# A recommendation tower on one core: a fourth wave of small tables by table lookup on TensorE, another release for gathers, and dense layers in whole-array matmuls

## The chip, the cores and the metric

One core of a Trainium2 chip runs the kernel. The metric is device time in microseconds (us), the median of the runs shown. The engines are TensorE (PE in the rows, its weight loads PEld), VectorE (DVE), ScalarE (ACT), GpSimd (POOL), and SyncE (SP), which only issues transfers.

## The reference, cut to what matters

A batch of 2048 samples has 40 categorical fields and 16 dense values. Each field has its own table with rows of 32 numbers: 1000 or 1250 rows in 20 tables, 12500 in 14, 125000 in 6. Everything is float32.

```
e = stack([tbl_f[ids[:, f]] for f in range(40)])        # (2048, 40, 32)
for each pair i < j of fields (780 of them):
    z[:, pair] = sum_de  e[:, i, d] * M[pair, d, e] * e[:, j, e]
h = concat([z, dense_ctx])                              # (2048, 796)
h = relu(h @ W_top1 + b_top1)                           # 796 -> 512
h = relu(h @ W_top2 + b_top2)                           # 512 -> 256
y = h @ W_top3                                          # 256 -> 1
```

## The kernel before, in words

The batch is cut into NB = 8 blocks of 256 samples, and each block into NS = 25 steps, 200 steps in all. The 40 fields stand in 10 groups of four; a group's embeddings lie as columns (`xcols`, 4 x 32 partitions by 256 samples), each field in the quarter of the partitions given by its number modulo 4. Fields come into `xcols` in two ways:

- **Cold fields** are gathered: GpSimd starts one indirect transfer per field and 128 samples (`gather`, line 618) into a ring of eight `rows` slots, up to four fields to a wave. TensorE transposes a wave (`turn`, one whole-array transpose per 128 samples where all four quarters are filled, line 663), and ScalarE copies it to `xcols` (line 859). In blocks 1 to 7 there are seven such waves, 28 fields and 56 gathers a block; block 0 gathers 28 fields in ten waves.
- **Hot fields** have small tables that are kept in SBUF, split in three bfloat16 parts. VectorE makes one-hot matrices from the ids (`one_hot`, line 970), one instruction for each run of neighbouring fields with the same number of rows per partition (`PER`, 8 or 10), and TensorE multiplies them with the table parts (`look_up`, line 710): for each of 8 or 10 places of a wave three parts times four fields. A wave has four fields; there are three waves. The lookups of block n + 1 mostly run in block n.

A step (`multiply`, line 736) multiplies two units of four 32 x 128 blocks of pair matrices with columns of `xcols`; operands lie in 32-row tiles of the array with all 128 columns, and a step signals twice (`s_y`), once for each pair of PSUM banks. VectorE multiplies the four banks with other columns (`products`, two instructions, lines 987 to 1001, which signal `s_prod`), and TensorE sums over 32 partitions with a selection matrix (`add_up`, line 755, outputs of 32 columns each, four side by side). Every second to fourth step a tile of 128 sums is copied out as `z`.

The dense layers of the block before are spread over the steps: `mlp` (line 781) does one or two of a block's 38 pieces a step. A piece is 128 rows of weights by 128 output columns (one column in the last layer) times 256 samples. Each of the 36 pieces of the first two layers is issued as four matmuls with 32 output columns, side by side like those of `add_up`. A float32 matmul shows as two MATMUL rows in the trace. The last block's dense layers come after the loop, as whole 128 x 128 matmuls (`tail_1`, line 790, and `tail_2`, line 799).

TensorE's order in a step is written out by hand: `multiply`, then what `items()` puts there (a `turn`, or half a `look_up`), then `add_up` and `mlp` of the step before. `items()` places turns and lookups by due steps, and `hot_steps()` places one-hots: it keeps a running account of how far VectorE is behind TensorE in units of 10 ns (a step's products cost 238, a one-hot 19 plus 6 a field; TensorE's work is 208 a step, 43 a piece, 46 a turn, 33 a place). While VectorE is behind by more than 10, a one-hot is made only in the step before its use; otherwise it is made ahead, in a ring of 16. `gather_steps()` gives each gather a step and a third of it: a third of 0 waits for the step's first pair of banks (`s_y`), the others for a product of VectorE (`s_prod`).

SyncE loads the pair matrices, the ids spread over the partitions (`spread_ids`), the dense weights (one tile a step from step 10), and the tables before step 0.

Of the kernel before, what the change touches and what calls it, by code (L numbers as in the profile page):

```python
# [26 lines left out]
P = 128  # L27
# [12 lines left out]

HOT = [(20, 21, 18, 23), (16, 25, 30, 15), (36, 33, 38, 11)]
HOT_FIELDS = [f for wave in HOT for f in wave]
HP = 125

TAB_ROWS = [(0, 112), (112, HP)]
PER = {f: 10 if f in (38, 11) else 8 for f in HOT_FIELDS}
PLACES = [max(PER[f] for f in wave) for wave in HOT]
TAB_AT = {f: sum(PER[e] for e in HOT_FIELDS[:j]) * D for j, f in enumerate(HOT_FIELDS)}
TAB = sum(PER.values()) * D
WAVE_TAB = [(TAB_AT[wave[0]], TAB_AT[wave[-1]] + PER[wave[-1]] * D) for wave in HOT]  # L50


ORDER = [5, 4, 7, 6, 3, 2, 8, 9, 0, 1]
COLD_FIRST = [[f for f in range(GF * g, GF * g + GF) if f not in HOT_FIELDS] for g in ORDER]
COLD = [[28, 17, 22, 19], [24, 29, 26, 31], [12, 13, 14, 27], [8, 9, 10, 35],
        [32, 37, 34, 39], [0, 1, 2, 3], [4, 5, 6, 7]]

ALL_HOT = tuple(range(NB))  # L60


def hot(n):

    return (0, 1, 2) if n in ALL_HOT else (0, 1)


def cold(n):
    return COLD_FIRST if n == 0 else COLD if n in ALL_HOT else COLD[:3] + [list(HOT[2])] + COLD[3:]

# [99 lines left out]
SPREAD_BY = SPREAD_AT + 3  # L170
DENSE_AT, W1_AT, W2_AT = 8, range(10, 24, 2), 23
W_DMAS = ZT + 4
# [32 lines left out]
def items():  # L205
# [77 lines left out]
def hot_slot(n, i, t):  # L283

    return hot_count(n) + sum(PLACES[k] for k in hot(n) if k < i) + t

# [90 lines left out]

def runs(fields):

    out = []  # L380
    for f in sorted(fields, key=lambda f: f % GF):
        g, q = divmod(f, GF)
        if out and out[-1][0] == g and out[-1][2] == D * q and out[-1][1] in (0, 2 * D):
            out[-1] = (g, out[-1][1], D * (q + 1))
        else:
            out.append((g, D * q, D * (q + 1)))
    return out


def tower(nc, ids, dense, tables, m_wide, w1, b1, w2, b2, w3, out):  # L390
    ctx = ExitStack()
    with ctx:
# [5 lines left out]

        with nc.sbuf_tensor("tab", [HP, TAB], F32) as tab:
# [16 lines left out]
        h1 = sb("h1", [P, H1T, BLK], F32)  # L416
        h2 = sb("h2", [P, H2T, BLK], F32)
        y = sb("y", [1, P, NB, BT], F32)

        idf = sb("idf", [P, MT, len(HOT_FIELDS)], F32)  # L420
        idh = sb("idh", [P, BT, len(HOT_FIELDS)], F16)
        eye = sb("eye", [P, P], F16)
        idt = sb("idt", [len(HOT_FIELDS), BATCH - BLK], F16)
        idb = sb("idb", [P, 2, len(HOT_FIELDS), BLK], F16)
# [84 lines left out]

        casts = [(0, 0), (1, 0), (0, 1), (1, 1), (0, 2), (1, 2), (2, 0), (2, 1), (2, 2)]  # L510
        rests = [(0, 0), (1, 0), (0, 1), (1, 1), (2, 0), (2, 1)]

        def load_tables(engine, i):
            for f in HOT[i]:
                src = tables[f].rearrange("(p t) d -> p (t d)", p=HP)
                for p0, p1 in TAB_ROWS:
                    engine.dma_start(tab[p0:p1, TAB_AT[f]:TAB_AT[f] + PER[f] * D], src[p0:p1, :]).then_inc(s_tab[i], DMA)

        @block.sync
        def _(sp):  # L520
# [27 lines left out]
            for w in range(NS):  # L548
# [31 lines left out]
        def _(pool):  # L580
# [18 lines left out]
            def gather(n, j):  # L599
# [5 lines left out]
                for i, f in enumerate(cold(n)[j]):  # L605
                    q = f % GF
# [24 lines left out]
        def _(pe):  # L631
# [24 lines left out]
            def turn(n, j):  # L656
# [3 lines left out]
                pe.wait_ge(s_rows[slot], landed(n, j))  # L660
                full = {f % GF for f in cold(n)[j]} == set(range(GF))
                for t in range(BT if full else 0):
                    last = pe.transpose(stage(at)[:, t * P:(t + 1) * P], rows[:, slot, t, :], ident[:, :])  # L663
                for t in range(0 if full else BT):
                    for f in cold(n)[j]:
                        q = f % GF
                        last = pe.matmul(stage(at)[D * q:D * (q + 1), t * P:(t + 1) * P], rows[:, slot, t, D * q:D * (q + 1)],  # L667
# [145 lines left out]
            pe.wait_ge(s_idh, 1)  # L813
            for i in range(len(HOT)):
# [5 lines left out]
            pe.wait_ge(s_spread, len(HOT))  # L820
            for n in range(NB):
# [20 lines left out]
        def _(act):  # L842
            def cast(i, part):
# [73 lines left out]
            for n in range(NB):  # L917
                for w in range(NS):
# [169 lines left out]
```

## Time and profile before

| what | value |
|---|---|
| runs shown, us | 682.3, 682.71, 684.81 |
| median, us | 682.71 |
| profiled execution, device time, us | 683.06 |
| its span, first to last instruction, us | 681.2 |
| granted TensorE clock, mean | 0.997 |
| TensorE matmul busy | 658.3 us (97%) |
| VectorE busy | 576.3 us (85%) |
| ScalarE busy | 179.9 us (26%) |
| GpSimd busy | 434.0 us (64%) |

The device time holds 1.9 us beside the span. Busy time is a union over an engine's instructions; matmuls are pipelined, so a busy TensorE may still have gaps between groups of matmuls. Those are read from start to start.

### The profile page before, as it was taken

What the parts mean: (1) busy time and instruction counts of PE and PEld (TensorE: products, weight loads), DVE (VectorE), ACT (ScalarE), POOL (GpSimd) and SP (SyncE); (2) the same over time, 40 slices, a digit from 0 to 9 for tenths busy, and PEclk for the clock granted to TensorE, in tenths of its full rate; (3) what the DMA queues carried; (4) which work ended last, traced back from release to release, by engine and by line L of the source; (5) the groups of instructions that cost most, each with busy time, mean ns of one, the idle gap of its engine ahead of it and who ended that gap; (6) DMA issues with size and microseconds to landing.
All of it is one profiled execution on the core that took longest, in us unless ns stands there. A gap on an engine that the chain in (4) does not pass through costs nothing.

```text
span 681.2 us, 25912 instructions
## 1 busy us (share of the span) xinstructions
PE 658.3 (97%) x11708; PEld 403.1 (59%) x11708; DVE 576.3 (85%) x751; ACT 179.9 (26%) x438; POOL 434.0 (64%) x462
## 2 busy tenths in 40 slices
PE   6589999999999999999999999999999999999998
PEld 5355555556555566556665566555665566555556
DVE  6779998889999999878997899988998788788870
ACT  6621223211432133212241224221342023402012
POOL 7777777777777776777667766677667776620000
PEclk9999999999999999999999999999999999999999
DMA  5233325011121110211021110211001110100000
GB/s 141 59 101 76 108 66 156 14 15 15 16 63 14 16 15 14 64 15 14 14 62 16 15 14 14 61 16 15 14 14 16 15 15 14 15 7 2 2 2 1
DMA packets 27016, 22.62 MB, mean 33 GB/s; under 512 B 11113, under 2 KB 23193, under 8 KB 26905
## 3 DMA queue, kind: packets, MB, share of 16 engines
q0 software_dynamic: 14336, 7.37, 8.1%
q1 hardware_dynamic: 11954, 13.08, 6.4%
q8 instruction: 93, 1.52, 0.9%
q10 hardware_dynamic: 616, 0.51, 0.3%
q14 instruction: 17, 0.14, 0.1%
HBM read 20.87 MB, written 0.05 MB: 31 GB/s over the span
## 4 chain that ended last, share of the span: by engine, by line
PE 88%; DVE 5%; POOL 3%; issue 2%; DMA 1%; ACT 1%; DVEq 0%; ACTq 0%
PE Y L736 30%; PE ZH L755 27%; PE ZH L781 16%; PE ZH L710 8%; POOL rows L618 3%; PE ZH L663 3%; DVE prod L1001 3%; DVE one L970 2%; PE Y L790 1%; PE Y L799 1%; PE ZH L790 0%; ACT xcols L859 0%; DMA idx<-ids 0%; DMA rows<-tbl,idx 0%; PE ZH L667 0%
## 5 line engine op out<-in xcount | busy, mean ns | idle before, releaser
L618 POOL DMA_INDIRECT rows<-tbl,idx x448 | 432.6, 966 | 166.3 <-issue 100.6
L1001 DVE TENSOR_TENSOR prod<-Y,xcols 128x1024 f32<-128x1024 f32 x336 | 395.3, 1219 | 67.4 <-PE Y L736 65.7
L736 PE MATMUL Y<-xcols,mats 32*128 32x256 f32 (+1 forms) x3712 | 234.4, 397 | 3.2 <-ACT xcols L859 3.2
L755 PE MATMUL ZH<-prod,sel 128*32 128x256 f32 x3200 | 221.0, 385 | 0.8 <-DVE prod L993 0.6
L736 PEld LDWEIGHTS Y<-xcols,mats 32*128 32x128 f32 (+1 forms) x3712 | 151.2, 170 | 87.2 <-issue 78.1
L859 ACT ACTIVATE xcols<-ZH 32x256 f32<-32x256 f32 (+3 forms) x219 | 82.5, 377 | 264.4 <-PE ZH L710 139.3
L755 PEld LDWEIGHTS ZH<-prod,sel 128*32 128x32 f32 x3200 | 90.2, 109 | 77.5 <-issue 29.2
L781 PE MATMUL ZH<-z,w_sb 128*32 128x256 f32 x1568 | 105.1, 379 | 0.0
L970 DVE TENSOR_SCALAR one<-idb,count 125x512 bf16<-125x512 f16 (+1 forms) x272 | 102.0, 429 | 2.8 <-ACT idb L869 2.7
L882 ACT ACTIVATE z<-ZH 128x256 f32<-128x256 f32 x56 | 21.5, 384 | 212.4 <-PE ZH L781 188.3
L710 PE MATMUL ZH<-one,parts 125*32 125x256 bf16 x2208 | 73.7, 274 | 2.6 <-DVE one L970 2.4
L781 PEld LDWEIGHTS ZH<-z,w_sb 128*32 128x32 f32 x1568 | 51.1, 110 | 33.5
L710 PEld LDWEIGHTS ZH<-one,parts 125*32 125x32 bf16 x2208 | 55.0, 96 | 24.2 <-DVE one L970 13.5
L781 PE MATMUL ZH<-h,w_sb 128*32 128x256 f32 (+1 forms) x476 | 43.7, 379 | 0.0
L991 DVE TENSOR_TENSOR prod<-Y,xcols 128x512 f32<-128x512 f32 x48 | 32.9, 686 | 6.0 <-PE Y L736 5.2
L993 DVE TENSOR_TENSOR prod<-Y,xcols 128x512 f32<-128x512 f32 x48 | 32.7, 681 | 0.0
L781 PEld LDWEIGHTS ZH<-h,w_sb 128*32 128x32 f32 (+1 forms) x476 | 17.7, 108 | 11.8
L663 PE MATMUL ZH<-ident,rows 128*128 128x128 f32 x102 | 22.3, 300 | 0.4 <-issue 0.4
L987 DVE TENSOR_TENSOR prod<-Y,xcols 128x1024 f32<-128x1024 f32 x16 | 18.8, 1219 | 3.5 <-PE Y L736 3.5
L663 PEld LDWEIGHTS ZH<-ident,rows 128*128 128x128 f32 x102 | 10.2, 140 | 17.8 <-issue 17.8
L875 ACT ACTIVATE xcols<-xcols 64x256 f32<-64x256 f32 x40 | 16.6, 414 | 0.8
L876 ACT ACTIVATE xcols<-xcols 64x256 f32<-64x256 f32 x40 | 16.5, 413 | 0.5
(48 smaller groups left out, 135.8 us busy)
## 6 DMA issues: line engine op xcount, KB each, us to landing
rows<-tbl,idx POOLq DMA_INDIRECT x448, 2.4
idb<-ids_turned SPq DMA_DIRECT2D x21, 256.0 KB
mats<-m_wide SPq DMA_DIRECT2D x16, 192.0 KB, 2.4
w_sb<-w SPq DMA_DIRECT2D x7, 256.0 KB
tab<-tbl SPq DMA_DIRECT2D x6, 112.0 KB
w_sb<-w SPq DMA_DIRECT2D x1, 512.0 KB
tab<-tbl ACTq DMA_DIRECT2D x4, 112.0 KB
mats<-m_wide SPq DMA_DIRECT2D x5, 64.0 KB
```

The costliest lines, as they stand in the source:

```text
L618: pool.indirect_dma_start(out=rows[:, slot, t, D * q:D * (q + 1)], out_offset=None, in_=tables[f], in_offset=bass.IndirectOffsetOnAxis(ap= ...
L663: last = pe.transpose(stage(at)[:, t * P:(t + 1) * P], rows[:, slot, t, :], ident[:, :])
L710: last = pe.matmul(stage(at)[D * q:D * (q + 1), :], parts[:, part, c:c + D], one[:, v % HOT_RING, q, :], start=t == 0 and part == 0, stop= ...
L736: last = pe.matmul(Y[p0:p1, bank, cols], mats[D * r:D * (r + 1), u * P + p0:u * P + p1], xcols[D * r:D * (r + 1), n % 2, UNITS[u][1], :], ...
L755: last = pe.matmul(Z[D * q:D * (q + 1), :], sel[:, GF * (SPAN - 1 - o):GF * (SPAN - 1 - o) + 32], prod[:, (2 * s + bank_of(k, q) // 2) % P ...
L781: last = pe.matmul(L[c:c + m, :], w[:, c:c + m], x, start=False, stop=k == MLP_STEPS[j] - 1, skip_group_check=True)
L859: last = act.activation(xcols[p0:p1, n % 2, g, :], stage(PASS[what, n, i])[p0:p1, :], ACT.Copy)
L882: act.activation(z[:, n % 2, tile, :], Z, ACT.Copy).then_inc(s_zs, 1)
L970: last = dve.tensor_scalar(one[:, v % HOT_RING, q0:q1, :], idb[0:HP, n % 2, GF * i + q0:GF * i + q1, :], count[per][:, t:t + 1], None, ALU ...
L991: dve.tensor_tensor(prod[:, half, :, 0:BLK], Y[:, pair:pair + 2, 0:BLK], xcols[:, n % 2, G:G + 1, :].to_broadcast([P, 2, BLK]), ALU.mult)
L993: dve.tensor_tensor(prod[:, half, :, BLK:BANK], Y[:, pair:pair + 2, BLK:BANK], xcols[:, n % 2, g:m + 1:m - g, :], ALU.mult).then_inc(s_pro ...
L1001: dve.tensor_tensor(prod[:, half, :, :].rearrange("p b (u c) -> p b u c", c=BLK), Y[:, pair:pair + 2, :].rearrange("p b (u c) -> p b u c", ...
```

## The change

Five things are done together.

1. A fourth hot wave (12, 13, 26, 37) is looked up in blocks 1 to 7; block 0 keeps three. Its tables have 10, 8, 10 and 10 rows per partition, so a place takes three one-hot instructions (two for the last two places). The fields leave the cold waves, which become six with 24 fields, 48 gathers a block. Fields 37 and 39 pass through another quarter (`MOVED`) and are copied back by ScalarE. The order of waves for blocks 1 to 7 is 0, 1, 3, 2, and a next block's lookups open at steps 12, 15, 18, 21 (before: 15, 18, 21; in block 0 8, 12, 16, 20, before 8, 12, 16).
2. The tables of the fourth wave are loaded at step 4 of block 0 into space that later holds weights; three casts on ScalarE (steps 6 to 8) and two subtractions on VectorE (steps 6 and 7) split them. SyncE waits for the casts before the first tile of W1, and the weights start a step later.
3. Ids are turned and spread for 16 fields in place of 12.
4. A gather waits for one of the two `s_y` signals of its step, never for a product; the planned spacing is 0.53 of a step in place of 0.43.
5. `mlp` issues each piece as one matmul with all its output columns.

```diff
-HOT = [(20, 21, 18, 23), (16, 25, 30, 15), (36, 33, 38, 11)]
+HOT = [(20, 21, 18, 23), (16, 25, 30, 15), (36, 33, 38, 11), (12, 13, 26, 37)]
+FIRST_HOT = 3
...
-PER = {f: 10 if f in (38, 11) else 8 for f in HOT_FIELDS}
+PER = {f: 10 if f in (38, 11, 12, 26, 37) else 8 for f in HOT_FIELDS}
...
-COLD = [[28, 17, 22, 19], [24, 29, 26, 31], [12, 13, 14, 27], [8, 9, 10, 35],
-        [32, 37, 34, 39], [0, 1, 2, 3], [4, 5, 6, 7]]
+COLD = [[28, 17, 22, 19], [24, 29, 14, 31], [8, 9, 10, 27], [32, 39, 34, 35], [0, 1, 2, 3], [4, 5, 6, 7]]
+MOVED = {37: 3, 39: 1}
...
 def hot(n):
-    return (0, 1, 2) if n in ALL_HOT else (0, 1)
+    return tuple(range(FIRST_HOT)) if n == 0 else (0, 1, 3, 2)
...
-DENSE_AT, W1_AT, W2_AT = 8, range(10, 24, 2), 23
+LATE_TAB_AT, LATE_CASTS = 4, (6, 7, 8)
+DENSE_AT, W1_AT, W2_AT = 9, range(11, 25, 2), 24
...
-LANDED, PER_STEP = 10, 2.4
-GATHER_EVERY, LANDS_IN = 0.43, 2.5
+LANDED, PER_STEP = 10, 2.05
+GATHER_EVERY, LANDS_IN = 0.53, 2.5
...
-            return w >= 8 + 4 * which[1] if n == 0 else w >= 15 + 3 * which[1]
+            rank = hot(which[0]).index(which[1])
+            return w >= 8 + 4 * rank if n == 0 else w >= 12 + 3 * rank
...
+                if w == LATE_TAB_AT:
+                    load_tables(sp, FIRST_HOT)
                 if w in W1_AT:
                     t = W1_AT.index(w)
+                    if t == 0:
+                        sp.wait_ge(s_cast, len(casts))
...
                         if start >= 0:
-                            step, third = divmod(int(3 * start), 3)
-                            if third == 0:
-                                pool.wait_ge(s_y, 2 * step + 1)
-                            else:
-                                pool.wait_ge(s_prod, 2 * step + third)
+                            pool.wait_ge(s_y, int(2 * start) + 1)
...
                     w, x = piece(n, j, k)
-                    for c in range(0, w.shape[1], D):
-                        m = min(D, w.shape[1])
-                        last = pe.matmul(L[c:c + m, :], w[:, c:c + m], x, start=False, stop=k == MLP_STEPS[j] - 1,
-                                         skip_group_check=True)
+                    last = pe.matmul(L[0:w.shape[1], :], w, x, start=False, stop=k == MLP_STEPS[j] - 1,
+                                     skip_group_check=True)
...
+                    if n == 0 and w in LATE_CASTS:
+                        cast(*casts[9 + LATE_CASTS.index(w)])
...
+                    if n == 0 and w in LATE_CASTS[:2]:
+                        rest(*rests[6 + LATE_CASTS.index(w)])
```

## Rows read from the trace of the kernel before

**Rows 1.** Busy time by engine: block 0 from step 8, blocks 1, 3, 7.

```profile
core 0: us, PE busy (x) PEld busy (x) DVE busy (x) ACT busy (x) POOL busy (x), PEclk, DMA share, GB/s
...
55.61:107.25 51.64, 49.40 (x890) 28.65 (x890) 50.05 (x69) 12.01 (x31) 39.15 (x42) 1.00 0.37 94
107.25:188.83 81.58, 80.62 (x1474) 47.98 (x1470) 71.86 (x92) 19.68 (x51) 62.08 (x65) 1.00 0.17 35
...
268.79:348.64 79.85, 79.66 (x1478) 48.39 (x1474) 70.61 (x91) 20.64 (x53) 56.25 (x59) 1.00 0.13 25
...
588.87:660.10 71.23, 70.32 (x1172) 40.11 (x1169) 60.40 (x58) 11.89 (x30) 9.21 (x10) 1.00 0.03 5
```

**Rows 2.** Who waited for whom, whole span: us in total, times, longest.

```profile
DVE prod L1001 <- PE Y L736: 65.7, 128, 3.4
...
PE ZH L667 <- DMA rows<-tbl,idx: 3.4, 2, 3.0
```

**Rows 3.** Timeline of TensorE in block 3: start, duration, merged matmuls.

```profile
283.76 1.16 PE L736 MATMUL Y<-xcols,mats 32*128 32x256 f32 x16
284.85 0.44 PE L663 MATMUL ZH<-ident,rows 128*128 128x128 f32 x2
285.21 1.07 PE L755 MATMUL ZH<-prod,sel 128*32 128x256 f32 x16
...
287.08 1.16 PE L736 MATMUL Y<-xcols,mats 32*128 32x256 f32 x16
...
289.05 1.05 PE L781 MATMUL ZH<-z,w_sb 128*32 128x256 f32 x16
290.03 1.16 PE L736 MATMUL Y<-xcols,mats 32*128 32x256 f32 x16
...
293.35 1.16 PE L736 MATMUL Y<-xcols,mats 32*128 32x256 f32 x16
...
295.88 1.16 PE L736 MATMUL Y<-xcols,mats 32*128 32x256 f32 x16
```

**Rows 4.** Timeline of the tail: whole-array matmuls behind 32-column ones.

```profile
663.85 0.59 PE L781 MATMUL ZH<-h,w_sb 128*1 128x256 f32 x2
...
664.37 0.48 PE L790 MATMUL Y<-z,w_sb 128*128 128x256 f32 x1
...
664.69 0.38 PE L790 MATMUL Y<-z,w_sb 128*128 128x256 f32 x1
...
667.71 4.70 PE L790 MATMUL Y<-z,w_sb 128*128 128x256 f32 x21
672.25 0.59 PE L790 MATMUL ZH<-z,w_sb 128*128 128x256 f32 x2
```

**Rows 5.** Timeline of TensorE in block 2: a step with a lookup half.

```profile
255.12 1.16 PE L736 MATMUL Y<-xcols,mats 32*128 32x256 f32 x16
256.21 1.82 PE L710 MATMUL ZH<-one,parts 125*32 125x256 bf16 x60
...
259.25 1.16 PE L736 MATMUL Y<-xcols,mats 32*128 32x256 f32 x16
```

**Rows 6.** Instruction groups by form: busy us, mean ns | idle before.

```profile
L618 POOL DMA_INDIRECT rows<-tbl,idx x448 | 432.6, 966 | 166.3 <-issue 100.6 <-DVE prod L1001 36.6 <-PE Y L736 19.8
...
L970 DVE TENSOR_SCALAR one<-idb,count 125x1024 bf16<-125x1024 f16 x128 | 57.7, 492 | 2.8 <-ACT idb L869 2.7
...
L790 PEld LDWEIGHTS Y<-z,w_sb 128*128 128x128 f32 x42 | 7.9, 190 | 1.5 <-issue 0.4
...
L956 DVE TENSOR_TENSOR tab<-tab,parts 125x1152 f32<-125x1152 f32 x2 | 2.7, 1348 | 0.6 <-ACT parts L849 0.6
```

**Rows 7.** Timeline of VectorE in block 1: ten one-hots of two fields.

```profile
173.60 3.30 DVE L970 TENSOR_SCALAR one<-idb,count 125x512 bf16<-125x512 f16 x10
```

**Rows 8.** Timeline of TensorE in block 1: two steps that hold that lookup.

```profile
173.78 1.16 PE L736 MATMUL Y<-xcols,mats 32*128 32x256 f32 x16
...
183.43 1.16 PE L736 MATMUL Y<-xcols,mats 32*128 32x256 f32 x16
```

More of the change, by code:

```diff
@@ L45 @@
 TAB_ROWS = [(0, 112), (112, HP)]
-PER = {f: 10 if f in (38, 11) else 8 for f in HOT_FIELDS}
+FIRST_FIELDS = HOT_FIELDS[:GF * FIRST_HOT]
+PER = {f: 10 if f in (38, 11, 12, 26, 37) else 8 for f in HOT_FIELDS}
 PLACES = [max(PER[f] for f in wave) for wave in HOT]
@@ L49, with quarter @@
 TAB = sum(PER.values()) * D
+FIRST_TAB = sum(PER[f] for f in FIRST_FIELDS) * D
 WAVE_TAB = [(TAB_AT[wave[0]], TAB_AT[wave[-1]] + PER[wave[-1]] * D) for wave in HOT]
 ORDER = [5, 4, 7, 6, 3, 2, 8, 9, 0, 1]
-COLD_FIRST = [[f for f in range(GF * g, GF * g + GF) if f not in HOT_FIELDS] for g in ORDER]
-COLD = [[28, 17, 22, 19], [24, 29, 26, 31], [12, 13, 14, 27], [8, 9, 10, 35],
-        [32, 37, 34, 39], [0, 1, 2, 3], [4, 5, 6, 7]]
-ALL_HOT = tuple(range(NB))
+COLD_FIRST = [[f for f in range(GF * g, GF * g + GF) if f not in FIRST_FIELDS] for g in ORDER]
+COLD = [[28, 17, 22, 19], [24, 29, 14, 31], [8, 9, 10, 27], [32, 39, 34, 35], [0, 1, 2, 3], [4, 5, 6, 7]]
+MOVED = {37: 3, 39: 1}
+def quarter(f, n):
+    return MOVED.get(f, f % GF) if n > 0 else f % GF
 def hot(n):
-    return (0, 1, 2) if n in ALL_HOT else (0, 1)
+    return tuple(range(FIRST_HOT)) if n == 0 else (0, 1, 3, 2)
 def cold(n):
-    return COLD_FIRST if n == 0 else COLD if n in ALL_HOT else COLD[:3] + [list(HOT[2])] + COLD[3:]
+    return COLD_FIRST if n == 0 else COLD
 def plan():
@@ L283, in hot_slot @@
 def hot_slot(n, i, t):
-    return hot_count(n) + sum(PLACES[k] for k in hot(n) if k < i) + t
+    return hot_count(n) + sum(PLACES[k] for k in hot(n)[:hot(n).index(i)]) + t
 def hot_count(n):
@@ L375, in gather_steps, with runs @@
     return at
-def runs(fields):
+def runs(fields, n):
     out = []
-    for f in sorted(fields, key=lambda f: f % GF):
+    for f in sorted(fields, key=lambda f: quarter(f, n)):
         g, q = divmod(f, GF)
-        if out and out[-1][0] == g and out[-1][2] == D * q and out[-1][1] in (0, 2 * D):
-            out[-1] = (g, out[-1][1], D * (q + 1))
+        r = quarter(f, n)
+        if q == r and out and out[-1][0] == g and out[-1][3] == D * q and out[-1][1] == out[-1][2] and out[-1][1] in (0, 2 * D):
+            out[-1] = (g, out[-1][1], out[-1][2], D * (q + 1), D * (r + 1))
         else:
-            out.append((g, D * q, D * (q + 1)))
+            out.append((g, D * q, D * r, D * (q + 1), D * (r + 1)))
     return out
@@ L397, in sem @@
             return ctx.enter_context(nc.semaphore(name))
-        with nc.sbuf_tensor("tab", [HP, TAB], F32) as tab:
+        with nc.sbuf_tensor("tab", [HP, FIRST_TAB], F32) as tab:
             pass
@@ L404, in tower @@
         mats = sb("mats", [P, NU * P], F32)
+        with nc.sbuf_tensor("late_tab", [HP, TAB - FIRST_TAB], F32) as late_tab:
+            pass
         w1_sb = sb("w1_sb", [P, ZT, HID1], F32)
@@ L417, in tower @@
         h2 = sb("h2", [P, H2T, BLK], F32)
+        with nc.sbuf_tensor("idf", [P, MT, len(HOT_FIELDS)], F32) as idf, \
+                nc.sbuf_tensor("idt", [len(HOT_FIELDS), BATCH - BLK], F16) as idt:
+            pass
         y = sb("y", [1, P, NB, BT], F32)
-        idf = sb("idf", [P, MT, len(HOT_FIELDS)], F32)
-        idh = sb("idh", [P, BT, len(HOT_FIELDS)], F16)
+        idh = sb("idh", [P, BT, len(FIRST_FIELDS)], F16)
         eye = sb("eye", [P, P], F16)
-        idt = sb("idt", [len(HOT_FIELDS), BATCH - BLK], F16)
         idb = sb("idb", [P, 2, len(HOT_FIELDS), BLK], F16)
@@ L507, in landed, with table @@
             return sum(BT * len(cold(a)[b]) * DMA for a, b in waves[k % RING:k + 1:RING])
-        casts = [(0, 0), (1, 0), (0, 1), (1, 1), (0, 2), (1, 2), (2, 0), (2, 1), (2, 2)]
-        rests = [(0, 0), (1, 0), (0, 1), (1, 1), (2, 0), (2, 1)]
+        casts = [(0, 0), (1, 0), (0, 1), (1, 1), (0, 2), (1, 2), (2, 0), (2, 1), (2, 2), (3, 0), (3, 1), (3, 2)]
+        rests = [(0, 0), (1, 0), (0, 1), (1, 1), (2, 0), (2, 1), (3, 0), (3, 1)]
+        def table(i):
+            c0, c1 = WAVE_TAB[i]
+            return tab[:, c0:c1] if i < FIRST_HOT else late_tab[:, c0 - FIRST_TAB:c1 - FIRST_TAB]
         def load_tables(engine, i):
@@ L516, in load_tables @@
                 for p0, p1 in TAB_ROWS:
-                    engine.dma_start(tab[p0:p1, TAB_AT[f]:TAB_AT[f] + PER[f] * D], src[p0:p1, :]).then_inc(s_tab[i], DMA)
+                    c = TAB_AT[f] - WAVE_TAB[i][0]
+                    engine.dma_start(table(i)[p0:p1, c:c + PER[f] * D], src[p0:p1, :]).then_inc(s_tab[i], DMA)
         @block.sync
@@ L605, in gather @@
                 for i, f in enumerate(cold(n)[j]):
-                    q = f % GF
+                    q = quarter(f, n)
                     for t in range(BT):
@@ L660, in turn @@
                 pe.wait_ge(s_rows[slot], landed(n, j))
-                full = {f % GF for f in cold(n)[j]} == set(range(GF))
+                full = {quarter(f, n) for f in cold(n)[j]} == set(range(GF))
                 for t in range(BT if full else 0):
@@ L665, in turn @@
                     for f in cold(n)[j]:
-                        q = f % GF
+                        q = quarter(f, n)
                         last = pe.matmul(stage(at)[D * q:D * (q + 1), t * P:(t + 1) * P], rows[:, slot, t, D * q:D * (q + 1)],
@@ L700, in look_up @@
                     pe.wait_ge(s_free, at)
-                    if n == 0:
-                        pe.wait_ge(s_cast, len(casts))
+                    if (n, i) in ((0, 2), (1, 3)):
+                        pe.wait_ge(s_cast, casts.index((i, 2)) + 1)
                 for t in places(i, half):
@@ L813, in _ @@
             pe.wait_ge(s_idh, 1)
-            for i in range(len(HOT)):
+            for i in range(FIRST_HOT):
                 widen(i)
@@ L819, in _ @@
                 fill(*what)
-            pe.wait_ge(s_spread, len(HOT))
+            pe.wait_ge(s_spread, FIRST_HOT)
             for n in range(NB):
@@ L848, in cast @@
                 c0, c1 = WAVE_TAB[i]
-                act.activation(parts[:, part, c0:c1], tab[:, c0:c1], ACT.Copy).then_inc(s_cast, 1)
+                act.activation(parts[:, part, c0:c1], table(i), ACT.Copy).then_inc(s_cast, 1)
             def save_cols(what, n, i):
@@ L857, in save_cols @@
                     act.wait_ge(s_prod, 2 * (n - 1) * NS)
-                for g, p0, p1 in runs(HOT[i] if what == "hot" else cold(n)[i]):
-                    last = act.activation(xcols[p0:p1, n % 2, g, :], stage(PASS[what, n, i])[p0:p1, :], ACT.Copy)
+                for g, p0, r0, p1, r1 in runs(HOT[i] if what == "hot" else cold(n)[i], n):
+                    last = act.activation(xcols[p0:p1, n % 2, g, :], stage(PASS[what, n, i])[r0:r1, :], ACT.Copy)
                 last.then_inc(s_free, 1)
@@ L902, in _ @@
             load_tables(act, 1)
-            for i in range(len(HOT)):
+            for i in range(FIRST_HOT):
                 spread(i)
@@ L943, in ids_fp16 @@
             def ids_fp16():
-                for j, f in enumerate(HOT_FIELDS):
+                for j, f in enumerate(FIRST_FIELDS):
                     last = dve.tensor_copy(idh[:, :, j:j + 1], idx[:, 0:BT, f:f + 1])
@@ L955, in rest @@
                 dve.wait_ge(s_cast, casts.index((i, part)) + 1)
-                dve.tensor_tensor(tab[:, c0:c1], tab[:, c0:c1], parts[:, part, c0:c1], ALU.subtract).then_inc(s_rest, 1)
+                dve.tensor_tensor(table(i), table(i), parts[:, part, c0:c1], ALU.subtract).then_inc(s_rest, 1)
             def one_hot(v):
```

## The prediction

> **What bounds the kernel now.** First the table of stretches [rows 1]. In block 3 (blocks 1 to 6 are alike, block 1 at 81.58 a little longer) TensorE is busy 79.66 of 79.85 us; VectorE has 9.2 us free and GpSimd 23.6. In block 0 from step 8 on VectorE is the fuller one, 50.05 of 51.64 us, with TensorE at 49.40. Then the list of waits [rows 2]: over the whole span TensorE waits 3.4 us for gathered rows, while VectorE waits 65.7 us for TensorE's `multiply`. So from block 1 on work added to TensorE is paid in full; in block 0 it is work added to VectorE; an indirect transfer saved is worth nothing as long as TensorE doesn't wait for rows. The granted clock is 1.00 in these stretches, the 2.4 GHz level, and TensorE gets no idler.
>
> Third, the timeline of TensorE's steps, read from start to start [rows 3]. A step with one dense piece takes 295.88 - 293.35 = 2.53 us, one with two 2.95, one with two and a turn 3.32. A piece is worth 0.42, a turn 0.37.
>
> **Dense pieces as whole-array matmuls.** In the tail 21 whole-array passes run from 667.71 to 672.25, 0.216 us each [rows 4]. A float32 matmul is two of them, 0.432. Four matmuls of 32 columns side by side cost 0.42. Nothing is gained in the piece itself; the array is simply filled in another way.
>
> What is lost is between the groups. Two pieces, four rounds of 0.216, take 289.05 to 290.03, 0.98 instead of 0.86 [rows 3]: 0.12 us pass before the row tiles of `multiply` start. Today `add_up` and `mlp` lie in one mode of the array, 32 output columns, and there is no seam between them. With the change the dense piece has a mode of its own, and every step has one seam more. The tail holds this very seam: two 32-column passes start at 663.85, so by 0.216 each a third would start at 664.28; the whole-array one starts at 664.37, and the one behind it 0.32 later instead of 0.216 [rows 4]. Together 664.69 - 663.85 - 3 x 0.216 = 0.19 us. Bounds from the nearest other seams: 0.15 below (a turn costs 0.37 for two passes of half the columns, 0.22, and puts one whole-array group between two modes), 0.23 above (the eight matmuls of `multiply`, 283.76 to 284.85, take 1.09 for four rounds of 0.216) [rows 3]. I take 0.19, the same pair of modes. The seam behind the piece, whole array to row tiles, replaces the one from 32 columns to row tiles; no row shows it, and I take it as equal. Whole-array pieces occur in 24 of 25 steps (the last layer has one output column and stays), for the dense layers of seven blocks: 168 x 0.19 = 32 us (25 to 39). Everything on TensorE queues behind a seam, so no other engine covers it.
>
> A sentence on the loads, apart from the sum: each whole-array pass has a weight load of 190 ns [rows 6], and it lies under the pass before, since 21 passes need 0.216 each [rows 4]. The Trainium skill, "TensorE: Matmul & The Clock Gate", Part 3, "The mechanism", says that a load overlaps matmuls in flight only when its row group differs, which a whole-array load's never does; here the trace disagrees. What the kernel would take if every load showed is the third rival.
>
> **The fourth wave.** A step with five places of a lookup takes 259.25 - 255.12 = 4.13 us [rows 5], 1.60 more than 2.53 [rows 3]: 0.32 a place. (Block 7, which looks nothing up, is 79.85 - 71.23 = 8.6 us shorter than block 3 [rows 1], and 26 places by 0.32 are 8.3.) Ten places are 3.2 us. Blocks 1 to 6 hold the lookups of blocks 2 to 7: 6 x 3.2 = 19.2 us on TensorE. One turn fewer in each of seven blocks: 7 x 0.37 = 2.6 us back [rows 3]. The 56 gathers that go (8 in each of 7 blocks) save GpSimd 54 us at 966 ns [rows 6], which nobody waits for [rows 2]: nothing. Evictions by ScalarE change by a copy here and there, and ScalarE has three quarters of block 3 free [rows 1]: nothing, unless a copy comes late to the one bank through which all turns and lookups go.
>
> VectorE's part: a one-hot of four fields takes 492 ns [rows 6], ten of two fields 3.30 us [rows 7], 0.33 each, so about 0.08 a field and, as an estimate from these, 0.25 for one field. The new wave needs two single ones and a pair for eight places (0.83 each) and one and a pair for two (0.58): 7.8 us a block. In blocks 3 to 6 this fits: VectorE has 9.2 us free [rows 1], and TensorE's longer block adds 24 x 0.19 + 3.2 - 0.4 = 7.4.
>
> **Block 0** has no such room: 1.6 us free of 51.64 [rows 1]. To it come the 7.8 us of one-hots for block 1 and two subtractions over 1216 columns, about 1.4 each by 1.348 for 1152 [rows 6]: 10.6. Less a little idle time I take 10 us. Below, 5, if the subtractions and some one-hots fall into the waits ahead of step 8; above, 16, if the new lookups' 3.2 us come one after the other with their one-hots and the tables land late, so that ScalarE's casts hold up its evictions, and VectorE's subtraction the products behind it. The later weights cost nothing: SyncE waits for casts made five or more steps earlier than W1 is needed, and the first piece runs in block 1.
>
> **Late one-hots.** Worked by the constants in the code, `hot_steps()` today ends block 0 with VectorE 728 behind: from step 6 on 19 steps by 238 - 208 = 30, and 1246 of one-hots, less 5 turns by 46 and 26 places by 33. It needs block 1's first twelve steps to pay this off. The new wave adds 8 x 81 + 2 x 56 = 760 and gives 330 of TensorE's work: some 1160, of which about 400 are left at step 12 of block 1. So the lookups of block 1 get each one-hot just a step ahead. Today this happens to one wave: its two steps take 183.43 - 173.78 = 9.65 us [rows 8] instead of 2 x 4.13 [rows 5], 1.4 lost. That wave has 18 one-hots of 0.33, 5.9 us; the new one 7.8, 1.9 more; two seams of 0.19 give 0.4 back to each. So 2.9 + 1.0 = 3.9 lost in a block planned late. By the same constants a block pays back some 330 (25 steps by 35 with their pieces, 6 turns by 46, 36 places by 33, less 2006 of one-hots): late in block 1 (2.5 more than today), block 2 (3.9), half of block 3 (2): 8 us. Below, nothing (real steps are longer than planned, which VectorE gains); above, 22, if blocks 2 to 6 all lose 3.9.
>
> **The release of gathers** by `s_y` in place of `s_prod` lets some start up to a product earlier, at half-step grain. It costs and gains nothing while rows arrive ahead; at most the 3.4 us [rows 2] come back. Spreading 16 ids instead of 12 is hidden the same way, by transfers that land steps ahead.
>
> **Sum.** 32 + 19.2 - 2.6 + 10 + 8 = 66.6 us onto the profiled execution's own 683.06 (its span of 681.2 and 1.9 around it): 749.7. The median of the runs lies 0.35 below that execution, so 749 us. All bounds together: 25 + 19.2 - 2.6 + 5 = 46.6, so 729; 39 + 19.2 - 2.6 + 16 + 22 = 93.6, so 776.
>
> **Rivals.**
> *The seam behind a whole-array piece is free*, since both modes use all 128 columns, and pays for the new one (or the pieces are still issued in 32 columns, which line 790's 128*128 rows speak against [rows 4]). Then 32 falls away: 717 us. Against it: row tiles to the turn's whole array, the same pair the other way round, pays (the 1.09 above [rows 3]). A sentence apart: by the Trainium skill, "TensorEngine Tiling (Array Packing)", Key Properties, any change of tiling mode drains TensorE, which leaves 749; no run here shows this pair. Chance 0.08.
> *VectorE becomes the bound.* One-hots late in every block: 2 more in block 3 and 3.9 in blocks 4 to 6, 13.7 more: 763. For it: 7.8 us go into 9.2 free; against it the 7.4 that TensorE's own growth gives. Chance 0.12.
> *Every weight load shows.* 36 pieces x 7 blocks x 2 loads x 0.19 = 96 us, of which 168 x 0.10 are in the seams: 79 more, 828. The first step would decide; rows 4 speak against it. Chance 0.02.
> *Faster: gathers set the pace.* Place: the `turn` that waits for `rows`. Price: 0.966 us and 166.3 / 448 = 0.37 of idle time each [rows 6]; 56 fewer are 75 us, and TensorE's new work would fall into its waits: 683 - 75 = 608. It decides once TensorE's waits for rows exceed the 66.6 us added; they are 3.4 [rows 2]. Chance 0.02.
>
> **How the numbers follow.** The forecast itself has 0.74, its own terms spreading it over 736 to 768; the rivals hold 0.24, and 0.02 stay for something unseen that cancels. The range 730 to 770 leaves out the first, third and fourth rival and the far ends of the rest, about 0.2. About half a per cent is what a measurement of this kernel can tell from no change: faster 0.02, within it 0.02, slower 0.96.
>
> **What would show it.** Dense pieces as 128*128 rows at 0.216 a pass; a step with one piece and no item at 2.72 instead of 2.53, with two 3.14. Blocks 4 to 6 at about 87 us. Block 0 some 10 us longer, with VectorE over 95% busy from step 8. TensorE waits for `one` in blocks 1 and 2, and lookups of ten places with gaps there. GpSimd 392 gathers. The prediction is wrong if the plain step stays at 2.53 (first rival), or if steps without lookups are longer than 3.2 by waits for `prod`.

## The result, and the profile after

The changed kernel takes 759.38 us (median of 9 runs, 755.35 to 761.33) against 683.77 (10 runs): 1.110 times, 95% interval 1.108 to 1.113, and 749 was forecast. Its profiled execution took 758.94 us with a span of 757.1, 75.9 us over the span before; 66.6 were forecast. One execution of the kernel before, run beside e5 to e8, was in a slower state (752.85 us at a granted clock of 0.846) and is left out of every median here.

First the stretches, by the starts of the blocks (block 0 from step 8, then blocks 1 to 6), as in [rows 1]:

```profile
core 0: us, PE busy (x) PEld busy (x) DVE busy (x) ACT busy (x) POOL busy (x), PEclk, DMA share, GB/s
58.24:119.95 61.71, 54.86 (x1004) 31.73 (x1005) 60.24 (x101) 14.74 (x35) 44.72 (x45) 1.00 0.29 73
119.95:210.14 90.19, 89.07 (x1366) 52.48 (x1367) 75.78 (x119) 19.81 (x52) 48.63 (x49) 1.00 0.17 40
210.14:301.10 90.96, 89.53 (x1372) 52.66 (x1371) 75.90 (x119) 20.64 (x54) 47.32 (x49) 1.00 0.10 23
301.10:391.38 90.28, 89.20 (x1372) 52.77 (x1371) 75.77 (x118) 21.44 (x55) 47.11 (x49) 1.00 0.11 23
391.38:481.55 90.17, 89.24 (x1373) 52.99 (x1372) 77.02 (x120) 21.41 (x55) 46.25 (x49) 1.00 0.12 23
481.55:570.93 89.38, 88.40 (x1372) 53.09 (x1371) 75.74 (x118) 21.59 (x56) 46.77 (x49) 1.00 0.11 23
570.93:659.85 88.92, 88.22 (x1371) 53.32 (x1370) 76.55 (x119) 20.75 (x53) 46.30 (x48) 1.00 0.08 11
```

Block 3 went from 79.85 to 90.28 us, and the six blocks 1 to 6 together from 481.6 to 539.9, 58.3 more. Block 0 grew from 84.9 (22.39 to 107.25) to 97.6 (22.38 to 119.95), 12.7 more, with VectorE still the fuller engine there: 60.24 of 61.71. From block 7 on to the end 92.3 became 97.3. GpSimd's busy time in block 3 fell from 56.25 of 79.85 us to 47.11 of 90.28, and no other engine gained by it.

The timeline of TensorE in block 4 shows the seam, to set beside [rows 3]:

```profile
404.52 1.16 PE L753 MATMUL Y<-xcols,mats 32*128 32x256 f32 x16
405.61 1.07 PE L772 MATMUL ZH<-prod,sel 128*32 128x256 f32 x16
406.61 0.70 PE L796 MATMUL ZH<-z,w_sb 128*128 128x256 f32 x2
407.24 1.16 PE L753 MATMUL Y<-xcols,mats 32*128 32x256 f32 x16
...
410.50 1.16 PE L753 MATMUL Y<-xcols,mats 32*128 32x256 f32 x16
...
412.59 1.13 PE L796 MATMUL ZH<-z,w_sb 128*128 128x256 f32 x4
413.65 1.16 PE L753 MATMUL Y<-xcols,mats 32*128 32x256 f32 x16
```

A step with one piece takes 407.24 - 404.52 = 2.72 us (2.53 before), one with two 413.65 - 410.50 = 3.15 (2.95). The two passes of the piece of 406.61, each by itself, and the last round of a piece in block 3 of the kernel before:

```profile
406.61 0.48 PE L796 MATMUL ZH<-z,w_sb 128*128 128x256 f32 x1
...
406.93 0.38 PE L796 MATMUL ZH<-z,w_sb 128*128 128x256 f32 x1
```

```profile
295.55 0.40 PE L781 MATMUL ZH<-z,w_sb 128*32 128x256 f32 x4
```

The added 0.2 lies ahead of the piece and in its first pass, as in the tail [rows 4]. `add_up` (eight float32 matmuls, four rounds of 0.216, 0.86) takes 1.00 up to the piece's start, where it took 0.89 (294.44 to 295.33) before, and the second pass starts 0.32 behind the first instead of 0.216. Nothing is added behind the piece: from its last pass to the next step pass 407.24 - 406.93 = 0.31 us, and 295.88 - 295.55 = 0.33 before.

The list of waits has what the steps don't explain: us in total, times, longest. First the changed kernel, then the one before.

```profile
PEld ZH L727 <- DVE one L987: 33.8, 103, 0.9
...
PE ZH L727 <- DVE one L987: 7.8, 23, 1.8
...
PE ZH L684 <- DMA rows<-tbl,idx: 4.5, 2, 3.7
```

```profile
PEld ZH L710 <- DVE one L970: 13.5, 42, 0.7
...
PE ZH L710 <- DVE one L970: 2.4, 9, 0.5
```

TensorE's lookups, weight loads and matmuls together, wait 41.6 us for one-hots instead of 15.9, in every block that holds lookups (0 to 6). Block 2 shows how, first VectorE, then TensorE, in the steps that hold the new wave:

```profile
277.94 3.51 DVE L987 TENSOR_SCALAR one<-idb,count 125x256 bf16<-125x256 f16 x15
281.37 2.35 DVE L1018 TENSOR_TENSOR prod<-Y,xcols 128x1024 f32<-128x1024 f32 x2
283.63 2.96 DVE L987 TENSOR_SCALAR one<-idb,count 125x256 bf16<-125x256 f16 x13
```

```profile
277.58 1.16 PE L753 MATMUL Y<-xcols,mats 32*128 32x256 f32 x16
278.90 1.08 PE L727 MATMUL ZH<-one,parts 125*32 125x256 bf16 x24 [0.16 <-DVE one L987]
280.20 1.82 PE L727 MATMUL ZH<-one,parts 125*32 125x256 bf16 x36 [0.22 <-DVE one L987]
...
283.44 1.16 PE L753 MATMUL Y<-xcols,mats 32*128 32x256 f32 x16
...
288.58 1.16 PE L753 MATMUL Y<-xcols,mats 32*128 32x256 f32 x16
```

A merged row shows the shape of its first instruction; 10 of these 28 make two fields. All 15 instructions for the first five places run while those places are being multiplied. The step takes 5.86 us and the next 5.14, where 2.72 and five places by 0.32 make 4.32. The 28 instructions took 6.5 us, not the 7.8 estimated.

### The profile page after: what moved, and what is told of

Read it like the earlier page. It is cut to its first block, busy times and chain, and to the rows that moved or that the text cites. A ratio compares the mean times of both kernels' runs of the same rounds, so it can differ in the third digit from the quotient of the medians.

```text
span 757.1 us, 24612 instructions
## 1 busy us (share of the span) xinstructions
PE 725.4 (96%) x10980; PEld 436.7 (58%) x10980; DVE 617.6 (82%) x953; ACT 184.1 (24%) x441; POOL 390.1 (52%) x406
## 3 DMA queue, kind: packets, MB, share of 16 engines
q8 instruction: 87, 1.43, 0.8%
## 4 chain that ended last, share of the span: by engine, by line
PE 78%; DVE 11%; POOL 4%; issue 3%; ACT 2%; DMA 1%; ACTq 0%; DVEq 0%
PE Y L753 24%; PE ZH L772 22%; PE ZH L796 18%; PE ZH L727 10%; DVE prod L1018 5%; DVE one L987 5%; POOL rows L635 4%; PE ZH L680 2%; ACT xcols L874 1%; PE Y L805 1%; DMA rows<-tbl,idx 1%; PE Y L814 1%; PE ZH L805 0%; DVE late_tab L973 0%; DMA idx<-ids 0%
## 5 line engine op out<-in xcount | busy, mean ns | idle before, releaser
L635 POOL DMA_INDIRECT rows<-tbl,idx x392 | 388.6, 991 | 299.7 <-PE Y L753 209.4
L987 DVE TENSOR_SCALAR one<-idb,count 125x512 bf16<-125x512 f16 (+2 forms) x468 | 142.7, 374 | 2.8 <-ACT idb L884 2.7
L772 PEld LDWEIGHTS ZH<-prod,sel 128*32 128x32 f32 x3200 | 92.5, 109 | 75.4 <-issue 33.0
L727 PE MATMUL ZH<-one,parts 125*32 125x256 bf16 x3006 | 108.8, 274 | 10.0 <-DVE one L987 7.8
L796 PE MATMUL ZH<-z,w_sb 128*128 128x256 f32 x392 | 114.5, 409 | 0.0
L727 PEld LDWEIGHTS ZH<-one,parts 125*32 125x32 bf16 x3006 | 70.1, 96 | 52.6 <-DVE one L987 33.8
L796 PEld LDWEIGHTS ZH<-z,w_sb 128*128 128x128 f32 x392 | 65.2, 189 | 50.5 <-issue 46.1
L796 PE MATMUL ZH<-h,w_sb 128*128 128x256 f32 (+1 forms) x140 | 46.3, 421 | 0.0
L1008 DVE TENSOR_TENSOR prod<-Y,xcols 128x512 f32<-128x512 f32 x48 | 32.9, 686 | 16.0 <-PE Y L753 16.0
L796 PEld LDWEIGHTS ZH<-h,w_sb 128*128 128x128 f32 (+1 forms) x140 | 19.0, 167 | 24.9 <-issue 23.1
L680 PE MATMUL ZH<-ident,rows 128*128 128x128 f32 x88 | 19.3, 300 | 0.0
```

What stands on the lines that cost most here:

```text
L635: pool.indirect_dma_start(out=rows[:, slot, t, D * q:D * (q + 1)], out_offset=None, in_=tables[f], in_offset=bass.IndirectOffsetOnAxis(ap= ...
L727: last = pe.matmul(stage(at)[D * q:D * (q + 1), :], parts[:, part, c:c + D], one[:, v % HOT_RING, q, :], start=t == 0 and part == 0, stop= ...
L772: last = pe.matmul(Z[D * q:D * (q + 1), :], sel[:, GF * (SPAN - 1 - o):GF * (SPAN - 1 - o) + 32], prod[:, (2 * s + bank_of(k, q) // 2) % P ...
L796: last = pe.matmul(L[0:w.shape[1], :], w, x, start=False, stop=k == MLP_STEPS[j] - 1, skip_group_check=True)
L987: last = dve.tensor_scalar(one[:, v % HOT_RING, q0:q1, :], idb[0:HP, n % 2, GF * i + q0:GF * i + q1, :], count[per][:, t:t + 1], None, ALU ...
L1008: dve.tensor_tensor(prod[:, half, :, 0:BLK], Y[:, pair:pair + 2, 0:BLK], xcols[:, n % 2, G:G + 1, :].to_broadcast([P, 2, BLK]), ALU.mult)
```

## The experiments

Medians, and beside each the median of the kernel before that was run along with it. Six start from the changed kernel, four from the one before.

| run | us | before |
|---|---|---|
| e1, pieces back in 32 columns | 731.13 | 683.37 |
| e2, only the pieces changed | 716.29 | 683.37 |
| e3, only the release changed | 683.64 | 683.37 |
| e4, two one-hot instructions a place | 744.86 | 683.37 |
| e5, account as measured | 747.20 | 684.09 |
| e6, tables two steps later | 756.10 | 684.09 |
| e7, two hot waves from block 4 | 671.44 | 684.09 |
| e8, one-hots ahead | 748.32 | 684.09 |
| e9, the edits of e1, e4 and e6 together | 713.32 | 683.54 |
| e10, two hot waves from block 3 | 677.23 | 683.54 |

**The seam (e1, e2).** e2 puts the new `mlp` into the kernel before; e1 puts the old one into the changed kernel:

```diff
-                    last = pe.matmul(L[0:w.shape[1], :], w, x, start=False, stop=k == MLP_STEPS[j] - 1,
-                                     skip_group_check=True)
+                    for c in range(0, w.shape[1], D):
+                        m = min(D, w.shape[1])
+                        last = pe.matmul(L[c:c + m, :], w[:, c:c + m], x, start=False, stop=k == MLP_STEPS[j] - 1,
+                                         skip_group_check=True)
```

> The kernel before with only the dense pieces as whole-array matmuls. Seam theory: 33 us more than before, 717 us, every step with whole pieces 0.20 longer, nothing else moved. If the cost came from the fourth wave's mixing with them and not from the seam: under 700.

> The changed kernel with its dense pieces again as four matmuls of 32 columns. Seam theory (one more change of mode in each of 168 steps, 0.197 us each): 33 us less than the changed kernel, 726 us, and a step with one piece and no item at 2.53 instead of 2.72. Rival (VectorE holds the lookup steps, so that the seams partly hide behind it): the lookup steps' stalls grow by up to 0.2 in each of 8 steps of blocks 1 to 6, and 726 to 736 us come out. If the seam were free: 759.

e2 measured 32.9 us over before, for 168 steps 0.196 each. Its timeline in block 3 has the step of 2.72 without any fourth wave:

```profile
291.84 1.16 PE L736 MATMUL Y<-xcols,mats 32*128 32x256 f32 x16
...
293.93 0.70 PE L779 MATMUL ZH<-z,w_sb 128*128 128x256 f32 x2
294.56 1.16 PE L736 MATMUL Y<-xcols,mats 32*128 32x256 f32 x16
```

Blocks 2 to 6 of e2 are 4.7 us longer each than before, which is 24 times 0.197. Block 1, where one-hots are late in the kernel before too, is 3.5 longer.

e1 takes away 28.2 of the 759.4, not 33: the rival of that run holds. Where VectorE is late, a seam is time that it gets for nothing, and without the seam TensorE waits for one-hots instead. The waits of the lookups for `one` grow from 41.6 (33.8 + 7.8) to 45.6 us in that run:

```profile
PEld ZH L727 <- DVE one L989: 37.4, 110, 0.8
...
PE ZH L727 <- DVE one L989: 8.2, 21, 1.8
```

**The release (e3).** The kernel before, with the changed kernel's wait:

```diff
-                            step, third = divmod(int(3 * start), 3)
-                            if third == 0:
-                                pool.wait_ge(s_y, 2 * step + 1)
-                            else:
-                                pool.wait_ge(s_prod, 2 * step + third)
+                            pool.wait_ge(s_y, int(2 * start) + 1)
```

> The kernel before with only the gathers' release changed to the pairs of banks (planned spacing left at 0.43). My theory: TensorE waits only 3.4 us for rows, so within 1.5 us of before, 684. Rival (starts a product earlier bring rows forward in block 0): up to 3 us less.

Ratio 1.0002, interval 0.9993 to 1.0012: no change that these runs could tell. The planned spacing of 0.53 was not tried alone.

**Late one-hots (e4, e5, e8).** Three ways to have them earlier or cheaper in the changed kernel. e4 exchanges two fields, so that a place takes two instructions:

```diff
-HOT = [..., (12, 13, 26, 37)]
+HOT = [..., (13, 12, 26, 37)]
-MOVED = {37: 3, 39: 1}
+MOVED = {13: 0, 12: 1, 37: 3, 39: 1}
```

> The changed kernel with fields 13 and 12 exchanged in the fourth wave, so that the three fields with ten rows lie side by side and a place takes two one-hot instructions instead of three. Theory that VectorE's work in the lookup steps makes the stalls of 1.7 to 3.8 us a block: 1.7 us of VectorE's work less in each of 7 blocks, 748 to 753. Theory that only the plan's account (which holds one-hots back) makes them: the account sinks by 112 units a block too, so block 2 and 3 gain, 4 to 6 don't: 754 to 758.

e5 leaves the instructions and counts TensorE's steps as they are; e8 leaves the counts and raises the limit:

```diff
-UNITS_SUMS, LAYER, MODE, TURNED, PLACE = 197, 43, 11, 46, 33
+UNITS_SUMS, LAYER, MODE, TURNED, PLACE = 197, 43, 11, 37, 32
+SEAM = 20
...
-        work += LAYER * len(mlp_part(w - 1 if w > 0 else NS - 1)[1])
+        work += LAYER * len(mlp_part(w - 1 if w > 0 else NS - 1)[1]) + (SEAM if w > 0 else 0)
```

```diff
-PRODUCTS, ONE_HOT, ONE_QUARTER, LATE = 238, 19, 6, 10
+PRODUCTS, ONE_HOT, ONE_QUARTER, LATE = 238, 19, 6, 250
```

> The changed kernel, but the account by which one-hots are placed counts TensorE's work as measured: 20 units for the seam, 37 a turn, 32 a place. It then has VectorE caught up at the end of block 1, and from block 2 on a part of the one-hots is made ahead. Theory that late planning makes the stalls of blocks 2 to 6 (13.0 us in all): most of them go, 747 to 752. Theory that VectorE's own work in the lookup steps makes them (three instructions a place): they stay within 4 us, 755 to 759.

> The changed kernel with the account's limit raised from 10 to 250 units, so that one-hots are made ahead as soon as a slot is free even where VectorE is counted 2.5 us behind. Late-planning theory: the stalls of blocks 1 to 6 fall from 16.8 us to under 8, about 750. Capacity theory: they move to other steps (products come late instead), 757 to 762.

e5 took 747.20 and e8 748.32, 12.2 and 11.1 us less than the changed kernel with every instruction still there: most of the loss is late planning, not VectorE's capacity. In e5 the first of the two steps in block 2 has no gap:

```profile
276.89 1.16 PE L754 MATMUL Y<-xcols,mats 32*128 32x256 f32 x16
277.98 1.82 PE L728 MATMUL ZH<-one,parts 125*32 125x256 bf16 x60
...
281.22 1.16 PE L754 MATMUL Y<-xcols,mats 32*128 32x256 f32 x16
...
285.56 1.16 PE L754 MATMUL Y<-xcols,mats 32*128 32x256 f32 x16
```

Both steps take 4.33 and 4.34 us, the sum of their parts. e4, at 744.86, is 14.5 below, beyond either theory's figures: it takes work from VectorE and from the account at once, and it gains in blocks 4 to 6 too. The lengths of the blocks in the profiled executions, from start to start, say where each run gains:

| block | before | changed | e4 | e5 | e8 |
|---|---|---|---|---|---|
| 0 | 84.9 | 97.6 | 96.8 | 96.9 | 99.3 |
| 1 | 81.6 | 90.2 | 88.9 | 90.2 | 90.1 |
| 2 | 80.0 | 91.0 | 88.0 | 88.4 | 88.9 |
| 3 | 79.9 | 90.3 | 88.0 | 88.0 | 88.0 |
| 4 | 80.2 | 90.2 | 87.7 | 87.7 | 87.7 |
| 5 | 79.9 | 89.4 | 88.3 | 88.3 | 88.3 |
| 6 | 80.2 | 88.9 | 87.5 | 87.5 | 87.5 |
| 7 to the end | 92.3 | 97.3 | 97.3 | 97.3 | 97.3 |

Three different cures end at the same lengths from block 4 on, with three one-hot instructions a place or two. So in the changed kernel the plan was still late there, by 2.5, 1.1 and 1.4 us. The three runs don't add up, since they cure the same waits. e8 makes block 0 longer: with one-hots made earlier a product comes late there, and `multiply` waits 1.9 us for it.

**The tables in block 0 (e6).**

```diff
-LATE_TAB_AT, LATE_CASTS = 4, (6, 7, 8)
+LATE_TAB_AT, LATE_CASTS = 6, (9, 10, 11)
```

> The changed kernel with the fourth wave's tables loaded at step 6 instead of 4 and cast at steps 9 to 11 instead of 6 to 8. Theory that the load of 0.6 MB holds back gathered rows at step 5 (a turn waits 3.7 us there) and its subtractions the one-hots of step 8: block 0 gets 2 to 5 us shorter, 754 to 757. Theory that block 0's growth is VectorE's added work alone: no change, 758 to 760.

756.10, 3.3 us less; in the profiled executions block 0 is 2.8 shorter (94.7 instead of 97.6). In the changed kernel SyncE starts the eight table transfers from 41.86 to 45.35, and the turn of step 5 then waits for rows. TensorE around it, and busy time with the granted clock (the last figure but two):

```profile
50.16 0.86 PE L684 MATMUL ZH<-ident,rows 128*32 128x128 f32 x9 [3.66 <-DMA rows<-tbl,idx]
...
50.98 1.96 PE L772 MATMUL ZH<-prod,sel 128*32 128x256 f32 x15
```

```profile
46.00:50.00 4.00, 0.50 (x10) 0.20 (x4) 1.13 (x1) 1.50 (x4) 3.08 (x4) 1.00 0.81 171
50.00:54.00 4.00, 3.84 (x44) 2.54 (x44) 0.00 (x0) 1.60 (x2) 3.08 (x4) 0.57 0.15 19
```

The transfer engines are 0.81 busy while the turn waits. Besides the wait, the clock falls to 0.57 in the 4 us behind it, mostly the 1.2 GHz level, and 15 matmuls of `add_up` take 1.96 us. In e6 the turn waits 1.92 us, the clock of these 4 us is 1.00, and the same 15 take 1.07:

```profile
48.83 0.53 PE L684 MATMUL ZH<-ident,rows 128*32 128x128 f32 x9 [1.92 <-DMA rows<-tbl,idx]
...
49.27 1.07 PE L772 MATMUL ZH<-prod,sel 128*32 128x256 f32 x15
```

How much of the gain is due to this is not shown. The edit also moves the two subtractions (1.42 us each), which in the changed kernel stand on VectorE ahead of the one-hots of step 8: that step takes 6.38 us there and 3.48 in e6, which is 5.6 ahead at step 9 and, with the subtractions done later, 2.8 at the end of the block. And in e1, with the tables at step 4, the same turn waits for ScalarE's copy (1.63) and not for rows, yet block 0 is 97.1 us long. Block 0 also differs between executions that do the same work in it. Here it is before, in e2 (which changes nothing in it), in the changed kernel and in e6:

```profile
22.39:107.25 84.86, 75.20 (x1344) 44.95 (x1344) 74.93 (x107) 22.81 (x54) 64.24 (x68) 0.98 0.36 91
```

```profile
22.38:109.02 86.64, 78.25 (x1346) 46.45 (x1346) 75.11 (x107) 22.78 (x54) 66.00 (x68) 0.92 0.34 90
```

```profile
22.38:119.95 97.57, 83.00 (x1458) 49.20 (x1459) 85.13 (x139) 26.80 (x59) 72.04 (x73) 0.95 0.34 84
```

```profile
22.40:117.14 94.74, 81.43 (x1459) 48.17 (x1459) 84.91 (x139) 26.79 (x59) 70.81 (x73) 0.98 0.34 87
```

The same work took 84.9 us at a mean granted clock of 0.98 and 86.6 at 0.92, and the changed kernel's 97.6 were at 0.95, e6's 94.7 at 0.98. Of the 2.8 us a part can be the clock; the 3.3 of the medians don't rest on one execution.

**What is left (e9).** e1, e4 and e6 together:

> The changed kernel with three of its costs taken out: pieces in 32 columns, two one-hot instructions a place, tables two steps later. What is left is the fourth wave itself and the release. If the costs add up: before plus 19.4 of lookups, less 2.6 of turns, plus 8 to 11 in block 0, plus 2 to 5 of late one-hots: 711 to 717. If the causes overlap (the same wait counted twice): over 720.

713.32 us, 29.8 over before. Block 0 gives 8.4 of it (93.3 instead of 84.9), lookups less turns are counted at 16.8, and the rest, some 5, is left for late one-hots. The fourth wave doesn't pay even with these three costs taken out.

**The other way (e7, e10).** If a wave of lookups, less the turn that it saves, costs TensorE 2.9 us a block and gathers are free, fewer hot waves must be faster. The kernel before can do that with one constant; the fields of the third wave are then gathered in the blocks left out:

```diff
-ALL_HOT = tuple(range(NB))
+ALL_HOT = tuple(range(4))
```

> The kernel before, taken the other way: blocks 4 to 7 have only two hot waves, the third is gathered there as an eighth cold wave (32 gathers more in all). If a hot wave costs TensorE 3.2 us a block and a turn 0.37, and gathers cost nothing while GpSimd keeps ahead: 4 x 2.9 = 11.5 us less than before, 672. Rival (GpSimd is then the bound, 64 gathers a block at 1.25 us make 80 us): 680 to 690, with TensorE waiting for rows in blocks 5 to 7.

671.44 us, ratio 0.981 (0.978 to 0.985): faster than both kernels, and 0.6 from the figure expected. Blocks 2 and 3 of it, the second holding lookups of two waves (blocks 4 and 5 take 76.83 and 76.63 us):

```profile
189.76:269.72 79.96, 79.96 (x1481) 48.56 (x1477) 76.37 (x103) 22.13 (x57) 60.86 (x63) 1.00 0.12 26
269.72:346.34 76.62, 76.43 (x1372) 45.28 (x1368) 67.56 (x77) 19.11 (x49) 58.08 (x61) 1.00 0.14 26
```

GpSimd starts 61 or 62 gathers in 76.7 us, one every 1.25. e10 asks it for eight more (`range(3)`):

> The kernel before with only two hot waves from block 3 on, one block more than in the run before. TensorE alone: 2.9 us less than that run, 668.5. GpSimd, which was already at 64 gathers in 80 us there, has eight more to do: if it is now the bound, TensorE waits for rows and 671 to 678 come out.

677.23 us (0.990, 0.988 to 0.992), slower than e7. GpSimd's gathers follow each other without a wait for another engine ("issue" is time in which the profile shows none):

```profile
515.02 0.94 POOL L618 DMA_INDIRECT rows<-tbl,idx  x1 [0.30 <-issue]
516.27 0.94 POOL L618 DMA_INDIRECT rows<-tbl,idx  x1 [0.30 <-issue]
```

Block 6 is 82.18 us long, and its step 7, from 521.24, shows the new bound:

```profile
524.98 0.41 PE L663 MATMUL ZH<-ident,rows 128*128 128x128 f32 x2 [2.58 <-DMA rows<-tbl,idx]
525.31 1.74 PE L755 MATMUL ZH<-prod,sel 128*32 128x256 f32 x16
```

Here the place that the fourth rival of the prediction named, a turn that waits for rows, costs time in a kernel that has only 40 gathers more than the one before. TensorE waits 2.58 us, and the clock falls behind the wait: 16 matmuls of `add_up` take 1.74 us instead of 1.07, and the granted clock of the 4 us behind it is 0.57 (the last figure but two again).

```profile
521.00:525.00 4.00, 1.43 (x25) 0.81 (x17) 3.18 (x3) 0.00 (x0) 2.83 (x3) 1.00 0.09 12
525.00:529.00 4.00, 4.00 (x38) 1.89 (x42) 0.00 (x0) 1.50 (x4) 3.08 (x4) 0.57 0.11 16
```

## Why the prediction was right, by its steps

The sum was 9.3 us short on the profiled execution (75.9 measured, 66.6 forecast), and its range, 730 to 770, held. Block 0, blocks 1 to 6 and the rest gave 12.7, 58.3 and 4.9.

- **What bounds the kernel.** Right. From block 1 on a microsecond more on TensorE was a microsecond more in the end (e2: 32.9 for 33 expected), and one less was about one less (e7: 12.7 for 11.5 expected), until GpSimd was full (e10).
- **Seam: 32 forecast, 32.9 measured alone.** The row in the tail gave the price, and the seam that no row showed, whole array to row tiles, cost as much as the one it replaced (0.31 us from the last pass to the step, 0.33 before): a step is 0.20 longer. The first rival (717) falls, and so does the third: two whole-array passes follow each other in a step, and two pieces take 0.43 more than one.
- **Lookups and turns: 19.2 - 2.6.** Right; steps with a lookup and no late one-hots take 4.33 and 4.34 us (e5), and 2.72 and five places by 0.32 make 4.32.
- **Block 0: 10 forecast, 12.7 measured.** The sum counted VectorE's work, 7.8 of one-hots and 2.8 of subtractions. Late tables stood only in the bound above, by way of the casts; a wait for gathered rows behind the table load, and the fallen clock behind that wait, stood nowhere, since the clock was taken as 1.00. e6 gives back 2.8 in the block, and the one-hots were priced too high (6.5 us a wave, not 7.8), which hid a part of the error. How it divides between the tables, the place of the subtractions and the granted clock stays open.
- **Late one-hots: 8 forecast, about 13 measured** (58.3 for blocks 1 to 6, less 6 x (24 x 0.197 + 3.2 - 0.37) = 45.4). The mechanism was right (e5, e8), the size wrong. Taken block by block in the same way, blocks 1 to 3 lost 7.4, close to the 8 forecast; the other 5.6 lie in blocks 4 to 6, for which the forecast had nothing. The sentence that failed is that a block pays back some 330 units, so that the account is clear after half of block 3. Worked by the constants, the account is clear at step 7 of block 3, but `hot_steps()` starts each step at zero or above, so that a lead of VectorE is not carried on, and the one-hots made from step 17 or 18 on put it behind again: 488, 394, 254, 173 and 138 units at the ends of blocks 2 to 6.
- **VectorE becomes the bound** (second rival, 763 us) has the measured time nearer to it than the forecast. Of what it describes, one-hots late in every block, about half came true: 6.4 of its 13.7 us more, 0.9 in block 3 and 5.6 in blocks 4 to 6. Its reason did not: VectorE is free for 14.5 us of block 3, and e5 fits the same work in.
- **Gathers and their release.** The release was worth nothing (e3). 56 gathers fewer brought nothing that shows, as forecast: TensorE's waits for rows went from 3.4 [rows 2] to 4.5 us. No run takes them away alone.
- **Signs.** The plain steps (2.72 and 3.15), VectorE over 95% busy in block 0 and 392 gathers came as forecast. Blocks 4 to 6 at about 87 us did not (90.2, 89.4, 88.9), but they came so, at 87.5 to 88.3, where the plan was mended.

## What to carry to other kernels

Count the changes of the array's mode in a loop, not only its matmuls: a form that costs the same per matmul cost 0.2 us more here at each of the 168 places where it stood between two others, and a row of the same pair of modes in the tail had given the price. Before moving work off an engine, see whether anything waits for it: here the move that paid was the opposite one, from the full TensorE to GpSimd, until its stream of 1.25 us a gather was full. And a schedule made from an account of costs has to be given the new costs with the new work; left alone, it lost some 12 us here (e5).

## What was not expected of the hardware

A wait of 3.7 us for rows, with TensorE 0.50 us busy in 4, was followed by a granted clock of 0.57 over the next 4 us, and so was the wait of 2.6 in e10, with 1.43 us busy in 4; behind the wait of 1.9 us at the first place the clock was 1.00 (e6). Matmuls of `add_up` took 1.96 us instead of 1.07 at 0.57. A wait in this kernel can so cost more than its length. The clock falls at other places too: over block 0 it was 0.98 in one execution and 0.92 in another with the same work there, and the block took 84.9 and 86.6 us.

One-hots over half the columns were not half as long. In the stream of block 2 one over 256 columns was followed by the next after 0.19 us, one over 512 by the product after 0.27 (281.37 above):

```profile
280.91 0.28 DVE L987 TENSOR_SCALAR one<-idb,count 125x256 bf16<-125x256 f16 x1
...
281.10 0.34 DVE L987 TENSOR_SCALAR one<-idb,count 125x512 bf16<-125x512 f16 x1
```

The ten over 512 of [rows 7] took 0.33 on the average. So the instruction over half the columns cost some 0.7 of the wider one here.
